# Four graph layers on one core: where layer one's product of edge attribute sums is made

### What does this kernel compute?

```python
# layer one
msg = x[src] + (edge_attr @ We + be)
agg = jax.ops.segment_sum(msg, dst, num_segments=x.shape[0])
h = (agg + x) @ W1 + b1
mean, var = jnp.mean(h, axis=0), jnp.var(h, axis=0)
h = (h - mean) * jax.lax.rsqrt(var + BN_EPS) * gamma + beta
h = jax.nn.relu(h) @ W2 + b2
# around every layer
x = _layernorm(x + layer(x), axis=-1)
```

### Which lines change?

The product of edge sums and weS leaves `l1_up`. It is now made in the build, a group (143 columns) at a time, one group behind, into bank 6; ScalarE writes it back over the first 64 rows of eaT. In hop 10 VectorE adds it, the bias and the product with w1 in one instruction, in place of ScalarE's pass with the bias. For this W1 is folded into weS in the first group: the weights are loaded through ScalarE's queue, ScalarE scales them, TensorE makes the two small products, and ScalarE evicts them (VectorE did so in hop 0). In the last block of hop 10 the previous block's product with w1 stands in the middle of the 25 products with C; it stood behind them.

```diff
-            for o_, i_ in ((weS[0:DE, :], We), (weS[DE:2 * DE, :], We), (weS[2 * DE:S1, :], be[None, :]), (w1[0:D, :], W1), (w1[D:P, :], W1), (w2[0:D, :], W2),
+            for o_, i_ in ((w2[0:D, :], W2),
...
# ScalarE
+            for o_, i_ in ((weS[0:DE, :], We), (weS[DE:2 * DE, :], We), (weS[2 * DE:S1, :], be[None, :]), (w1[0:D, :], W1), (w1[D:P, :], W1)):
+                act.dma_start(o_, i_).then_inc(s_w1, 16)
...
+            def edge_part(g):
+                act.activation(eaT[0:D, bass.ds(g * (WG * W), WG * W)], bank[0:D, 6, 0:WG * W], ACT.Copy).then_inc(s_mev, 1)
-            def build_group(i, par, more):
+            def build_group(i, par, more, before_it=True):
                 for w in range(WG):
+                    if w == 6 and before_it:
+                        act.wait_ge(s_mea, i * 2 + par)
                     evict(i, par, w)
...
+                    if w == 6 and before_it:
+                        edge_part(i * 2 + (par - 1))
+                    if w == 4 and not before_it:
+                        act.wait_ge(s_wet, 1)
+                        act.activation(weT[:], bank[0:D, 6, 0:S1], ACT.Copy).then_inc(s_weT, 1)
+                    if w == 8 and not before_it:
+                        act.wait_ge(s_ew, 1)
+                        act.activation(weS[:], bank[0:S1, 6, P:P + D], ACT.Copy).then_inc(s_weS, 1)
...
+            act.wait_ge(s_w1, 5 * 16)
+            act.activation(w1[D:P, :], w1[D:P, :], ACT.Copy, scale=1.0 / LO).then_inc(s_wes, 1)
+            act.activation(weS[DE:2 * DE, :], weS[DE:2 * DE, :], ACT.Copy, scale=1.0 / LO).then_inc(s_wes, 1)
+            build_group(0, 0, True, False)
+            build_group(0, 1, True)
+            with act.Fori(1, G // 2 - 1) as i:
-            with act.Fori(0, G // 2 - 1) as i:
...
-            def l1_hidden(b):
-                t0, n = BL[b]
-                act.wait_ge(s_h, b + 1)
-                act.activation(eaT[0:D, t0 * P:(t0 + n) * P], bank[0:D, b, 0:n * P], ACT.Identity, bias=vecs[:, 0:1]).then_inc(s_hT, 1)
# VectorE
+                v.wait_ge(s_h, b + 1)
+                v.scalar_tensor_tensor(eaT[0:D, t0 * P:(t0 + n) * P], bank[0:D, b, 0:n * P], vecs[:, 0:1], eaT[0:D, t0 * P:(t0 + n) * P], ALU.add, ALU.add).then_inc(s_hT, 1)
                 v.wait_ge(s_hT, b + 1)
                 c.add(v.bn_stats(bst[:, b, :], eaT[0:D, t0 * P:min((t0 + n) * P, N)]))
# TensorE
+            def edge_part(g):
+                pe.wait_ge(s_eaev, g + 1)
+                pe.wait_ge(s_mev, g + 1)
+                pe.matmul(bank[0:D, 6, 0:WG * W], weS[:], eaT[0:S1, bass.ds(g * (WG * W), WG * W)], start=True, stop=True).then_inc(s_mea, 1)
...
+                    if par and w == 2:
+                        pe.wait_ge(s_weS, 1)
+                        edge_part(0)
+                    if not par and w == 3:
+                        pe.wait_ge(s_wes, 2)
+                        pe.matmul(bank[0:D, 6, 0:S1], weS[:], ident[0:S1, 0:S1], start=True, stop=True).then_inc(s_wet, 1)
+                    if not par and w == 7:
+                        pe.wait_ge(s_weT, 1)
+                        pe.matmul(bank[0:S1, 6, P:P + D], weT[:], w1[0:D, :], start=True, stop=True).then_inc(s_ew, 1)
                     window(0, par, w, par == 0)
...
+                        if w == 2:
+                            edge_part(i * 2 + (par - 1))
                         window(i, par, w, False)
...
+                    if kk == 10 and b == NB - 1:
+                        pe.wait_ge(s_gh, kk * NB + NB)
+                        turned(b, par, 0, T // 2)
+                        l1_up(b - 1)
+                        turned(b, par, T // 2, T).then_inc(s_agg, 1)
+                        continue
...
-                    pe.matmul(bank[0:D, 7, 272:272 + S1], weS[:], ident[0:S1, 0:S1], start=False, stop=False)
...
-                elif b == 5:
-                    pe.wait_ge(s_weT, 1)
-                    pe.wait_ge(s_wmax, 1)
-                    pe.matmul(bank[0:S1, 7, 0:D], weT, w1[0:D, :], start=True, stop=True).then_inc(s_ew, 1)
...
-                pe.matmul(bank[0:D, b, 0:n * P], w1[:], zT[:, b % 2, 0:n * P], start=True, stop=False)
-                pe.matmul(bank[0:D, b, 0:n * P], weS[:], eaT[0:S1, t0 * P:(t0 + n) * P], start=False, stop=True).then_inc(s_h, 1)
+                pe.matmul(bank[0:D, b, 0:n * P], w1[:], zT[:, b % 2, 0:n * P], start=True, stop=True).then_inc(s_h, 1)
             def after1(b):
-                if b >= 1:
+                if 1 <= b < NB - 1:
                     l1_up(b - 1)
             hop(10, 0, gathered(10), after1)
             l1_up(NB - 1)
```

More of the change, by code:

```diff
@@ L143, in gnn_kernel @@
             woff = bb("woff", [P, WG, K], F32)
+            weT = bb("weT", [D, S1], F32)
             ki = bb("ki", [P, 2, WG, K], I32)
@@ L214, in gnn_kernel @@
         l16 = zT[:].rearrange("p s c -> p (s c)")[:, 3 * P * 2:3 * P * 2 + (GS + H) // 2].bitcast(F16)
-        weT = z[:].rearrange("p s n c -> p (s n c)")[0:D, 2 * H * D + GS + H + 4:2 * H * D + GS + H + 4 + S1]
         amax = sb("amax", [P, 2, 2 * H], F32)
@@ L442, in gnn_kernel @@
         s_ew = sem("s_ew")
+        s_w1 = sem("s_w1")
+        s_wes = sem("s_wes")
+        s_wet = sem("s_wet")
+        s_weS = sem("s_weS")
+        s_mea = sem("s_mea")
+        s_mev = sem("s_mev")
+        g_mea = sem("g_mea")
+        g_mev = sem("g_mev")
         s_wmax = sem("s_wmax")
@@ L785, in _ @@
             act.activation(nrm[:, 0:2, :], nrm[:, 2:4, :], ACT.Sqrt).then_inc(s_dsq, 1)
+            act.wait_ge(s_mea, G)
+            edge_part(G - 1)
             act.wait_ge(s_flag, 1)
@@ L804, in l1_turned @@
                 act.activation(zT[:, b % 2, 0:n * P], bank[:, b, 0:n * P], ACT.Copy).then_inc(s_at, 1)
-            def l1_hidden(b):
-                t0, n = BL[b]
-                act.wait_ge(s_h, b + 1)
-                act.activation(eaT[0:D, t0 * P:(t0 + n) * P], bank[0:D, b, 0:n * P], ACT.Identity, bias=vecs[:, 0:1]).then_inc(s_hT, 1)
-            for b in range(NB + 1):
-                if b < NB:
-                    l1_turned(b)
-                if b >= 1:
-                    l1_hidden(b - 1)
+            for b in range(NB):
+                l1_turned(b)
             act.wait_ge(s_bnv, 1)
@@ L818, in _ @@
             act.wait_ge(s_bn, 1)
+            act.wait_ge(s_hT, NB)
             def relu(b):
@@ L1162, in _ @@
                 v.wait_ge(g_close, 1)
+                v.wait_ge(s_mev, G + 1)
                 v.tensor_scalar(nrm[:, 2, :], bank[:, 7, 0:T], 1.0, None, ALU.max).then_inc(g_taken, 1)
@@ L1171, in _ @@
                 v.sem_inc(g_dmax, 1)
+                for b, (t0, n) in enumerate(BL):
+                    v.wait_ge(g_mea, b + 1)
+                    v.tensor_copy(eaT[0:D, t0 * P:(t0 + n) * P], bank[0:D, b, 0:n * P]).then_inc(g_mev, 1)
+                v.wait_ge(g_mev, NB)
                 v.wait_ge(g_dsq, 1)
@@ L1220, in weights @@
                 if step == 0:
-                    v.wait_ge(s_w, 17 * 16)
+                    v.wait_ge(s_w, 12 * 16)
                     v.wait_ge(s_att, 32)
-                    c.add(v.tensor_scalar(weS[DE:2 * DE, :], weS[DE:2 * DE, :], 1.0 / LO, None, ALU.mult))
-                    c.add(v.tensor_scalar(w1[D:P, :], w1[D:P, :], 1.0 / LO, None, ALU.mult))
                     for e in range(2):
@@ L1248, in weights @@
                     v.tensor_scalar(nad_w[:], whl[:, :, GS:GS + H].rearrange("p a h -> p h a")[:, :, :, None].to_broadcast([P, H, 2, P]), -1.0, None, ALU.mult).then_inc(s_whl, 1)
-                elif step == 4:
-                    v.wait_ge(s_ew, 1)
-                    c.add(v.tensor_copy(weS[:], bank[0:S1, 7, 0:D]))
                 else:
                     v.wait_ge(s_wsqs, 1)
-                    v.tensor_copy(weT, bank[0:D, 7, 272:272 + S1]).then_inc(s_weT, 1)
                     c.add(v.tensor_reduce(wmax[:], bank[0:1, 7, 0:GS + H], AX, ALU.max))
@@ L1263, in _ @@
                     weights(b - 1)
-                elif b == NB - 1:
-                    weights(4)
             for kk in range(1, 9):
@@ L1729, in _ @@
             pe.sem_inc(s_ohused, AGO)
+            pe.sem_inc(s_mev, 1)
             def begin(b):
@@ L1808, in _ @@
             pe.matmul(bank[0:1, 7, 256:259], onesP[:], chk[:], start=True, stop=True).then_inc(s_chks, 1)
+            edge_part(G - 1)
+            pe.wait_ge(s_mev, G + 1)
             pe.wait_ge(s_flag, 1)
@@ L1837, in _ @@
                 last.then_inc(g_close, 1)
+                for b, (t0, n) in enumerate(BL):
+                    pe.matmul(bank[0:D, b, 0:n * P], weS[:], eaT[0:S1, t0 * P:(t0 + n) * P], start=True, stop=True).then_inc(g_mea, 1)
+                pe.wait_ge(g_mev, NB)
+            pe.wait_ge(s_mev, G + 1)
             def hop(kk, par, which, after=None):
@@ L1865, in hop @@
                             after(b)
+                    if kk == 10:
+                        l1_up(NB - 2)
             FIRST = 3
```

### What did one profiled run look like?

The page is one execution under the profiler, slowest core; times in us unless marked ns, Lnnn a source line. Parts: engine busy times, 40 slices in busy tenths (PEclk is TensorE's granted clock), DMA queues, the critical chain, the costliest instruction groups (busy, mean ns, idle before and its releaser), DMA issues.

```text
span 1206.9 us, 38933 instructions
## 1 busy us (share of the span) xinstructions
PE 1086.6 (90%) x16043; PEld 997.0 (83%) x16043; DVE 861.6 (71%) x2306; ACT 641.4 (53%) x1172; POOL 59.6 (5%) x106
## 2 busy tenths in 40 slices
PE   4766666679999999999998999599999999999997
PEld 3656655679999999999954999489989988998996
DVE  5999999975434444443732635688999999899997
ACT  2777777730000000000112402689999999999997
POOL 1000000001111111111000102000000000000000
PEclk7899999999999999999999899699999999999999
DMA  5555555410000000000000000000000000000000
GB/s 79 70 76 73 76 76 76 64 36 3 2 3 3 3 2 3 2 3 2 3 1 1 2 3 2 2 2 2 2 2 2 2 2 2 2 2 2 8 13 14
DMA packets 133086, 21.78 MB, mean 18 GB/s; under 512 B 132295, under 2 KB 132679, under 8 KB 132932
## 3 DMA queue, kind: packets, MB, share of 16 engines
q1 hardware_dynamic: 130228, 19.02, 10.8%
q10 hardware_dynamic: 2704, 0.53, 0.3%
HBM read 18.74 MB, written 0.80 MB: 16 GB/s over the span
## 4 chain that ended last, share of the span: by engine, by line
PE 71%; DVE 5%; ACT 3%; issue 1%; ACTq 0%; POOL 0%; DVEq 0%
PE bank L1948 33%; PE bank L2076 18%; PE bank L2072 8%; PE bank L1891 3%; PE bank L2144 2%; ACT Mr L935 2%; PE bank L1883 2%; DVE Mr L1554 1%; PE bank L1875 1%; PE bank L2047 1%; PE bank L2040 1%; PE bank L1918 1%; PE bank L1975 0%; ACT F L875 0%; PE bank L1996 0%
## 5 line engine op out<-in xcount | busy, mean ns | idle before, releaser
L1948 PE MATMUL bank<-GH,C 128*128 128x128 f16 x7100 | 397.9, 219 | 0.0
L1948 PEld LDWEIGHTS bank<-GH,C 128*128 128x128 f16 x7100 | 396.9, 98 | 0.1
L2076 PE MATMUL bank<-F,Mr 128*128 128x260 f16 (+1 forms) x2538 | 321.9, 261 | 6.1 <-DVE Mr L1554 4.8
L2076 PEld LDWEIGHTS bank<-F,Mr 128*128 128x128 f16 x2538 | 213.7, 98 | 30.2 <-DVE Mr L1554 5.5
L1554 DVE TENSOR_TENSOR Mr<-Mr,C 128x640 f16<-128x640 f16 x461 | 208.9, 484 | 33.1 <-ACT Mr L935 29.7
L777 ACT ACTIVATE plo<-bank 128x256 f32<-128x256 f32 (+1 forms) x84 | 30.1, 360 | 362.5 <-PE bank L1948 346.7
L2072 PE MATMUL bank<-FN,C 128*128 128x130 f16 x1945 | 187.4, 220 | 0.1
L1766 PE MATMUL bank<-ohk,ohp 128*128 128x100 f16 (+3 forms) x1452 | 114.9, 215 | 80.5 <-ACT C L738 34.7
L1198 DVE TENSOR_TENSOR S<-bank,plo 128x256 f32<-128x256 f32 (+1 forms) x84 | 33.1, 394 | 209.0 <-ACT plo L777 209.0
L935 ACT ACTIVATE Mr<-cold,eaT 128x640 f16<-128x640 f32 x231 | 173.3, 819 | 8.8 <-PE bank L2076 7.8
L935 ACT ACTIVATE Mr<-eaT 128x640 f16<-128x640 f32 x230 | 172.5, 818 | 7.6 <-PE bank L2076 6.6
(11 more groups left out here) (267 smaller groups left out, 1000.6 us busy)
## 6 DMA issues: line engine op xcount, KB each, us to landing
raw<-in_edges_dram SPq DMA_DIRECT2D x237, 68.0 KB, 2.4
xs<-in_x_dram SPq DMA_DIRECT2D x1, 800.0 KB, 4.7
out_dram<-xs SPq DMA_DIRECT2D x4, 160.0 KB
raw<-in_edges_dram ACTq DMA_DIRECT2D x5, 68.0 KB, 3.2
dsts<-in_dst_dram SPq DMA_DIRECT2D x1, 240.0 KB
dsts<-in_dst_dram ACTq DMA_DIRECT2D x1, 180.0 KB
cold<-in_L_gnn_W_dram SPq DMA_DIRECT2D x2, 64.0 KB
z<-in_L_gnn_att_src_dram SPq DMA_DIRECT2D x1, 128.0 KB, 2.7
```

The costliest lines, as they stand in the source:

```text
L1948: last = pe.matmul(bank[:, b, jj * 2 * D:(jj + 1) * 2 * D], C[:, t, (t0 + jj) * P:(t0 + jj + 1) * P], GH[:, par, t, :], start=t == 0 and j ...
L2076: return pe.matmul(bank[:, k, a_:z_], Mr[:, mi % RB, j * P:(j + 1) * P], F[:, t, a_:z_], start=start, stop=t == T - 1)
```

### What were the times without the change?

| what | value |
|---|---|
| median of three runs | 1208.15 us |
| profiled execution: its own time, and its span | 1208.78 us, 1206.9 us |
| TensorE products, busy | 1086.6 us (90% of the span) |
| VectorE, busy | 861.6 us (71%) |
| ScalarE, busy | 641.4 us (53%) |
| mean granted TensorE clock | 0.971 of full |

### Did it help?

The changed kernel took 1205.86 us in the median (16 runs, 1205.38 to 1207.55), the kernel before 1208.37 us (16 runs, 1207.40 to 1210.60). The profiled execution took 1205.69 us, with a span of 1204.1 us (before 1208.78 and 1206.9 us).

What follows compares the result with a forecast made beforehand. TensorE was taken to bound hop ten and VectorE the build. Gains of 4.3, 1.1 and 0.9 us sum to 6.3, less some 0.5 in the build: from 1208.37 to 1202.4 us, range 1200.0 to 1205.5 in 8 of 10 cases.

Steps and rivals of the forecast that it cites:

- Hop ten's blocks: Hop ten, blocks 0 to 4: taking out the product of edge sums with weS saves 5 x 0.86 = 4.3 us.
- Its tail: End of hop ten, after the last block's aggregation: 2.3 us against 3.4, a gain of 1.1 us.
- the four pieces behind the last block: End of hop ten: a 128-column turn, a 128-column product, an addition and statistics, estimated at 1.3 us together.
- Hop zero's small products: Hop zero: two small products leave, 0.53 us and an estimated 0.4 us, together a gain of 0.9 us.
- the 0.53 us piece: Hop zero: a piece on the chain, read as a small product that goes, saving 0.53 us.
- The second small product: Hop zero: the small product with w1 goes, estimated at 0.4 us.
- The build keeps its length but for 0.5 us: Build: VectorE is the bound, so added work leaves the length unchanged except some 0.5 us at the start.
- the spare time: Build: TensorE and ScalarE each have some 2.4 us spare per 9.1 us group, against under 1 us added.
- the way to the other side: Build: VectorE stops once a group, 0.4 us in 22 groups, 8.8 us, giving 1210.7 us; slower overall had 0.03.
- the wait for the weights: Start of the build: ScalarE waits for the weights before its first eviction, some 0.5 us.

### Why the prediction missed

The measured outcome is 2.5 us faster, 1205.86 us, where 1202.4 (1200.0 to 1205.5) was forecast. The main cause of the gain is what was forecast, the product that left hop ten: hop ten went from 48.44 to 43.25 us. The main cause of the shortfall is TensorE's clock together with a pause in its instructions at the start of hop zero, which the prediction did not have: the same 100 products took 10.48 us for 7.11. In the two profiled executions 3.0 us of the forecast gain are missing: 3.4 were lost in hop zero, 0.85 more than forecast in the build, 0.3 in hop zero's small products and 0.2 in hop ten, and 1.7 not forecast were gained behind hop ten.

- **Hop ten's blocks, forecast 4.3 us.** Right: a block repeats every 6.73 us for 7.59, 0.86 us each.
- **Its tail, forecast 1.1 us.** 0.9 us: 4.10 us for 4.98 from the last block's first product to the last statistics. The estimate of 1.3 us for the four pieces behind the last block held. With the previous block's product put back behind the last block this stretch took 4.57 us, so 0.5 us is the placing and the rest the shorter product.
- **Hop zero's small products, forecast 0.9 us.** A misread row: the 0.53 us piece that was counted is the product for the sums of squares, which stays. The one that left is the 0.26 us piece behind it. The second small product, estimated at 0.4 us, was 0.26 us on the chain too, and the stretch from the first 100 products to hop ten became 0.6 us shorter (344.38 us for 344.99).
- **The build keeps its length but for 0.5 us.** The reason was right in the steady part: VectorE stayed full, and its one-hot instructions held a constant lag of 1.23 us over 19 groups. (A group took 10.3 us and not 9.1, so the spare time was larger than counted; this changed nothing. And 1210.7 us for the way to the other side leaves the 0.5 us out.) The size was 1.23 us and its cause another than the wait for the weights: 0.26 us were there before the first window, most of it before any weight was loaded, and a net 0.97 us came by group three, when the clock was at half from 48 to 54 us and VectorE stood 1.2 us for ScalarE. In profiled executions with ScalarE's added evictions this fall was there in five of six, also with 20 of the 22 products left out; without the evictions it was there in none of three, also with all the products. So the fall goes with the evictions; by what step is not shown. The lag at the first window differs by 1 us between executions, so this term is known to no better than that.
- **The step that failed: the end of the build was taken to hand over to hop zero unchanged.** The prediction counted no loss there. Added code put hop zero 61 instructions further on in TensorE's program, and 17 products in, TensorE stood for 0.96 us with nothing in the profile to wait for. That place and not work makes the pause is shown both ways: the kernel before with only its skipped branch made 60 instructions longer paused 0.66 us after 17 products, and its 100 products took 8.95 us for 7.11; the changed kernel with the branch 60 shorter had no pause and took 8.15 and 8.28 us. That the pause is a wait for a load of code is an inference. A packet of an instruction queue moves within 1 us of the start of hop zero, in the changed kernel between 257.5 and 258.0 us; it does so in the executions without a pause as well. The profile counts 117 packets and 1.92 MB on that queue, 16 KB each. The Trainium skill, "Advanced Engine Details and Errata", section "ISA Cache", gives lines of 16 KB, 256 instructions, and the size of these packets agrees.
- **Why 3.4 us and not 0.96.** The clock was at half when hop zero began in both kernels. Before, TensorE ran on without a break and had 2.4 GHz after 3 us; after, the whole stretch from 258 to 266 us was at 0.50. Without the pause the changed kernel still had 8.2 us and not 7.1, so about 2.2 us of the 3.4 go with the pause and about 1.1 with a clock that came back later than before for a reason not isolated. That second part is not firm: in seven profiled executions of kernels with the change or most of it and no pause the 100 products took 7.00 to 8.59 us. The Trainium skill, "TensorE: Matmul & The Clock Gate", section "HAM oscillation — how this bites in real kernels", tells of waits that leave the next work cold at half clock. This trace agrees in kind: hop zero begins at half clock after TensorE has stood 2.3 us (2.6 before).
- **What it cost in time.** Less than in the trace of hop zero. The changed kernel had a ratio of 0.9979 (0.9973 to 0.9986); with its code moved it had 0.9965 (0.9953 to 0.9977) in a set that was as even, 1.7 us less, though the intervals overlap. By medians on two other chips it was 1206.80 and 1205.26 us, 1.5 us. So the place of the code accounts for about half of the 3.5 us between forecast and result: without the pause the kernel gains 4.2 us (1204.43 for 1208.66), still less than the 5.8 forecast. Given to the kernel before by a longer skipped branch, the pause cost 0.2 us in the median (ratio 1.0005, 0.9996 to 1.0014). Part of the loss comes back: in all three profiled executions with the pause the half clock behind hop ten lasted 13.7 us and the stretch from the last statistics to the end took 548.2 to 548.6 us; in all eight without it these were 17.1 us and 549.3 to 550.3 us. Why is not shown.
- **The way to the other side was forecast wrongly in kind, and it exists.** A hold-up of VectorE in every group never came. But on two chips 10 of 34 runs of kernels with both products and evictions took 1208.7 to 1218.9 us at a mean clock of 0.947 to 0.961; in the one of 1216.08 us, which was profiled, VectorE idled 11.8 us between 100 and 200 us at a mean clock of 0.73. The other two sets, 22 runs, had none. On one chip the ratio was 1.0005 (0.9982 to 1.0028), no gain clear of noise.

**What stays open.** Which of the added parts makes those uneven runs. Without the products and evictions (4 runs) and with the products alone (5 runs) on the two uneven chips none showed it; at 10 in 34, nine even runs would come up by chance about one time in 20 (24/34 to the ninth is 0.04). The evictions alone were tried on an even chip only. And the clock can fall in the middle of the build without any added work: in the kernel before with only its skipped branch longer it did so once, at 115 us for 3.4 us, and VectorE lost 0.4 us. Also open: why the half clock behind hop ten ends sooner where hop zero pauses.

### What carries over to other kernels?

Work taken off TensorE's own chain came out as the trace of the kernel before had it, 0.86 us a block. But work and code that are put elsewhere move every later instruction, and where TensorE starts a long run after a wait, 60 instructions more in a branch that is never taken were worth 2 us in the trace of that stage, and between 0.2 and 1.9 us in the whole time: look at the first 100 products of each stage for a new "issue" piece and at the granted clock. And a stage that another engine bounds still depends on TensorE's clock: this build had 27% of TensorE's time spare at 2.4 GHz (36.29 us busy of 50) and none at 1.2 (6.00 of 6), so run such a kernel on more than one chip and look at the highest runs beside the median.

### What was not expected of the hardware?

- Instructions that are never executed changed the time of those that are: a pause of 0.66 to 0.96 us 17 products into hop zero, there in three profiled executions of kernels with hop zero at instruction 1657 or 1658, and in none of eight with it at 1597 or 1598.
- A loss of 2.0 us early in the kernel was gone at its end: the stretch from hop ten's last statistics to the end took 548.2 us in place of 550.3 us, with the granted clock behind hop ten at 0.77 in place of 0.72. The same 0.77 stands in every profiled execution with the pause, also where hop ten ended earlier than in the kernel before, and 0.72 to 0.74 in every one without it.
- One program gave 1203.8 to 1205.6 us on one chip and 1203.0 to 1216.5 us on another, while the kernel before stayed within 1.5 us of itself beside it on both.
